# A weighted sum turned round: fp32 values as weights in strips of the array, with the low parts of the weights and of V left out and the splitting of the context moved between engines

### What does this kernel compute?

```python
x = x + xattn(layernorm(x), ctx, ctx)
x = x + attn(layernorm(x))
x = x + moe(layernorm(x))
...
def xattn(xq, xk, xv):      # xq 1x128x256, xk = xv = ctx 1x12544x256
    q, k, v = proj(xq, Wq), proj(xk, Wk), proj(xv, Wv)     # 16 heads of 16
    dot = scaling * jnp.einsum('bmhf,bnhf->bhmn', q, k)
    attn = jax.nn.softmax(dot, axis=-1)
    out = jnp.einsum('bhmn,bnhf->bmhf', attn, v)
    return jnp.einsum('bmhf,ehf->bme', out, Wo_hf) + bo
```

### What does the change do?

The weighted sum is turned round. V of one head, 16 columns and the ones, is now the stationary side (128 keys by 17), and the 128 columns of weights_f move, both in plain fp32; the output of a head lies in a strip of 32 rows of o_ps[0], and consecutive heads take different strips. No low part of the weights and no second or third part of V is made. ScalarE's copy of V is the only one, now in fp32. VectorE makes ctx_lo, which GpSimd made. After the loop the heads' outputs are copied out, their denominators spread over the strip by a matmul with a constant, and the quotient goes into four fp32 matmuls with a padded wo_sb, in place of a transposition and two matmuls.

```diff
@@ -46,9 +46,8 @@
 PR = 2 * HD
 Q4 = 4
 HH = H // 2
-VP = 3
-VC = VP * HD + 1
-VS = VC + 1
+VC = HD + 1
+NT = P // PR
 NSLOT = 3
 KROWS = slice(0, NSLOT * PR)
 ONE_ROWS = slice(NSLOT * PR, P)
...
@@ -84,6 +83,9 @@
         "eye": (r[:, None] - NSLOT * PR == np.arange(H)),
         "slot": np.broadcast_to(np.arange(E * EW), (P, E * EW)),
+
+        "spread": (r[:, None] == r[None, :] // PR * PR + HD),
+        "den": (r[:, None] % PR == HD),
     }
     assert all(parts[k].shape[1] == n for k, n in CONST.items())
     return np.concatenate([parts[k].astype(np.float32) for k in CONST], axis=1)
@@ -112,7 +114,7 @@
         m1_sb = sb("m1_sb", [P, E, KT, F])
-        wo_sb = sb("wo_sb", [P, KT, D])
+        wo_sb = sb("wo_sb", [P, H // NT, D])
         w1_sb = sb("w1_sb", [P, KT, 3 * D])
         w2_sb = sb("w2_sb", [P, KT, D])
         wg_sb = sb("wg_sb", [P, KT, E])
...
@@ -150,15 +153,13 @@
         wq_sb = before.enter_context(nc.sbuf_tensor("wq_sb", [P, KT, NSLOT * D], F32))
         before.close()
         weights_f = [ssb(f"weights_f{i}", [P, HH * T]) for i in range(4)]
-        weights_lo = [ssb(f"weights_lo{i}", [P, HH * T], FP16) for i in range(4)]
         kst = [ssb(f"kst{i}", [P, NPAIR, GC * CH], F32R) for i in range(2)]
         ctx_f = [ssb(f"ctx_f{i}", [P, KT, CH]) for i in range(2)]
         ctx_hi = [ssb(f"ctx_hi{i}", [P, KT, CH], F32R) for i in range(RING)]
         ctx_lo = [ssb(f"ctx_lo{i}", [P, KT, CH], F32R) for i in range(RING)]
         k_hi = [ssb(f"k_hi{i}", [P, KT, GC * CH], F32R) for i in range(2)]
         k_lo = [ssb(f"k_lo{i}", [P, KT, GC * CH], F32R) for i in range(2)]
-        v_st = [ssb(f"v_st{i}", [P, KEYT, H, VS], BF16) for i in range(RING)]
-        v_rest = ssb("v_rest", [P, KEYT * D])
+        v_st = [ssb(f"v_st{i}", [P, KEYT, H, VC]) for i in range(RING)]
         q_st = ssb("q_st", [P, NPAIR, 2, T], F32R)
         wk_hi = ssb("wk_hi", [P, KT, D], F32R)
         wk_lo = ssb("wk_lo", [P, KT, D], F32R)
...
@@ -355,8 +351,15 @@
             if c == 0:
                 sp.dma_start(c_sb[:, EARLY:], consts[:, EARLY:]).then_inc(pro("rows"), 16)
-                for dst, src in ((wo_sb, wo), (w1_sb, w1), (w2_sb, w2), (wg_sb, wg)):
+                for dst, src in ((w1_sb, w1), (w2_sb, w2), (wg_sb, wg)):
                     sp.dma_start(dst[:, :, :], src).then_inc(pro("rows"), 16)
+            if c == 2:
+                sp.wait_ge(pro("wo_zero"), 1)
+                for j in range(NT):
+                    for odd in range(2):
+                        row = P // 2 * odd + HD * j
+                        sp.dma_start(wo_sb[PR * j:PR * j + HD, odd::2, :], wo[row:row + HD, :, :])\
+                          .then_inc(pro("rows"), 16)
             if c == 1:
                 sp.dma_start(b1c_sb[:, :], b1c).then_inc(pro("rows"), 16)
                 for dst, src in ((bo_sb, bo), (b1v_sb, b1v), (b2_sb, b2)):
@@ -391,23 +394,11 @@
                     expert_load(sp, c.it)
             chunks(sp, body)
-        def pool_ctx_lo(pool, s, c, k):
+        def dve_ctx_lo(dve, s, c, k):
             b = c.ring(k)
-            pool.wait_ge(s("ctx_hi"), c.n(k + 1))
-            nc.gpsimd.tensor_tensor(ctx_lo[b][:, :, :], ctx_f[c.parity(k)][:, :, :], ctx_hi[b][:, :, :].bitcast(F32),
+            dve.wait_ge(s("ctx_hi"), c.n(k + 1))
+            nc.vector.tensor_tensor(ctx_lo[b][:, :, :], ctx_f[c.parity(k)][:, :, :], ctx_hi[b][:, :, :].bitcast(F32),
                                     ALU.subtract).then_inc(s("ctx_lo"), 1)
-
-        def pool_values(pool, s, c, k):
-
-            b = c.ring(k)
-            rest = v_rest[:, :].rearrange("p (t h d) -> p t h d", t=KEYT, h=H)
-            pool.wait_ge(s("v_rest"), c.n(k + 1))
-            nc.gpsimd.tensor_tensor(v_st[b][:, :, :, HD:2 * HD], rest,
-                                    zero[:, :].unsqueeze(2).unsqueeze(3).to_broadcast([P, KEYT, H, HD]),
-                                    ALU.add).then_inc(s("v_mid"), 1)
-            pool.wait_ge(s("v_mid"), c.n(k + 1))
-            nc.gpsimd.tensor_tensor(v_st[b][:, :, :, 2 * HD:3 * HD], rest, v_st[b][:, :, :, HD:2 * HD],
-                                    ALU.subtract).then_inc(s("v_ready"), 1)
         def pool_rstd(pool, s):
@@ -421,33 +412,13 @@
             nc.gpsimd.memset(kst[b][ONE_ROWS, :, cols].bitcast(F32), 1.0).then_inc(pro("cleared"), 1)
             pool.wait_ge(pro("cleared"), n)
-        def pool_pass(pool, s, first):
-            c = Chunk(0)
-            pool_ctx_lo(pool, s, c, 0)
-            if first:
-                pool_rstd(pool, pro)
-            pool_ctx_lo(pool, s, c, 1)
-            if first:
-                pool.wait_ge(s("ctx_lo"), 2)
-                pool_ones(pool, 0, slice(0, CH), CLEARED + 2)
-            pool_ctx_lo(pool, s, c, 2)
-            if first:
-                pool.wait_ge(s("ctx_lo"), 3)
-                pool_ones(pool, 1, slice(0, GC * CH), CLEARED + 3)
-            pool_ctx_lo(pool, s, c, 3)
-            pool_values(pool, s, c, 0)
-            pool_ctx_lo(pool, s, c, 4)
-            pool_values(pool, s, c, 1)
-            if first:
-                pool.wait_ge(s("v_ready"), 2)
-                pool_ones(pool, 0, slice(CH, GC * CH), CLEARED + 4)
-
-            def body(c):
-                if c.has(AHEAD + 1):
-                    pool_ctx_lo(pool, s, c, AHEAD + 1)
-                if c.has(2):
-                    pool_values(pool, s, c, 2)
-            chunks(pool, body)
+        def pool_first(pool):
+            pool_rstd(pool, pro)
+            pool.wait_ge(pro("rstd"), 1)
+            pool_ones(pool, 0, slice(0, CH), CLEARED + 2)
+            pool_ones(pool, 1, slice(0, GC * CH), CLEARED + 3)
+            pool_ones(pool, 0, slice(CH, GC * CH), CLEARED + 4)
+            nc.gpsimd.memset(wo_sb[:, :, :], 0.0).then_inc(pro("wo_zero"), 1)
         def pe_keys(pe, s, c, k, m):
@@ -471,7 +442,7 @@
             if t == 0:
                 pe.wait_ge(s("ctx_lo"), c.n(k + 1))
                 if c.has(k - 1):
-                    pe.wait_ge(s("v_rest"), c.n(k))
+                    pe.wait_ge(s("v_ready"), c.n(k))
             n = 0
             for src, w in ((ctx_hi, wv_hi), (ctx_hi, wv_lo), (ctx_lo, wv_hi)):
                 for e in range(KT):
@@ -502,15 +473,15 @@
             t, half = i // 2, i % 2
             b = c.ring(0)
-            pe.wait_ge(s("weights_lo"), Q4 * c.n(0) + (i + 1))
+            pe.wait_ge(s("weights"), Q4 * c.n(0) + (i + 1))
             if i == 0:
                 pe.wait_ge(s("v_ready"), c.n(1))
-            hi = hi_view(weights_f[i][:, :])
             for h in range(HH):
-                for w in (hi, weights_lo[i][:, :]):
-                    mm = nc.tensor.matmul(o_ps[half][:, h * VS:h * VS + VC], w[:, h * T:(h + 1) * T],
-                                          v_st[b][:, t, half * HH + h, 0:VC], start=False, stop=False,
-                                          skip_group_check=True)
+                head = half * HH + h
+                row, g = PR * (head % NT), head // NT
+                mm = nc.tensor.matmul(o_ps[0][row:row + VC, g * T:(g + 1) * T], v_st[b][:, t, head, :],
+                                      weights_f[i][:, h * T:(h + 1) * T], start=False, stop=False,
+                                      skip_group_check=True)
             mm.then_inc(s("weighted"), 1)
         def pe_max(pe, s, n0, nk):
@@ -547,7 +518,7 @@
         def pe_pass(pe, s, first):
-            for half in [0, 1] * (WARM if first else 1):
+            for half in [1, 0] * (WARM if first else 1):
                 nc.tensor.matmul(o_ps[half][:, :], zeros[:, 0:P], zeros[:, :], start=True, stop=False,
                                  skip_group_check=True)
             c = Chunk(0)
@@ -648,7 +619,7 @@
             if c.has(k - RING):
                 act.wait_ge(s("weighted"), Q4 * c.n(k - RING + 1))
             nc.scalar.activation(v_st[b][:, :, :, 0:HD], v_ps3.rearrange("p t (h d) -> p t h d", h=H),
-                                 ACT.Copy).then_inc(s("v_hi"), 1)
+                                 ACT.Copy).then_inc(s("v_ready"), 1)
         def act_weights(act, s, c, i):
             act.wait_ge(s("scores"), Q4 * c.n(0) + (i + 1))
@@ -700,21 +671,6 @@
             nc.vector.tensor_tensor(k_lo[b][:, :, c.cols(k)], k_ps3, k_hi[b][:, :, c.cols(k)].bitcast(F32),
                                     ALU.subtract).then_inc(s("k_lo"), 1)
-        def dve_values(dve, s, c, k):
-            b = c.ring(k)
-            dve.wait_ge(s("v_hi"), c.n(k + 1))
-            if c.has(k - 1):
-                dve.wait_ge(s("v_ready"), c.n(k))
-            nc.vector.tensor_tensor(v_rest[:, :].rearrange("p (t h d) -> p t h d", t=KEYT, h=H),
-                                    v_ps3.rearrange("p t (h d) -> p t h d", h=H), v_st[b][:, :, :, 0:HD],
-                                    ALU.subtract).then_inc(s("v_rest"), 1)
-
-        def dve_weights(dve, s, c, i):
-
-            dve.wait_ge(s("weights"), Q4 * c.n(0) + (i + 1))
```

(98 more changed lines are left out.)

### What did one profiled run look like?

The page is one execution under the profiler, slowest core; times in us unless marked ns, Lnnn a source line. Parts: engine busy times, 40 slices in busy tenths (PEclk is TensorE's granted clock), DMA queues, the critical chain, the costliest instruction groups (busy, mean ns, idle before and its releaser), DMA issues.

```text
span 479.5 us, 13640 instructions
## 1 busy us (share of the span) xinstructions
PE 406.4 (85%) x5465; PEld 368.0 (77%) x5467; DVE 427.3 (89%) x371; ACT 279.9 (58%) x359; POOL 290.9 (61%) x170
## 2 busy tenths in 40 slices
PE   7497989888998898899888988998898889747797
PEld 4497979888888797789777987897888878634344
DVE  4947999999999999999999999999999999973622
ACT  3326767766767576568575766675676767530010
POOL 5538567686768676867677676768676866600000
PEclk9858989999989999899999899998998999987999
DMA  5165876449638756577487476674973555009800
GB/s 192 44 155 131 236 170 147 116 102 253 154 83 207 175 135 180 122 168 211 87 234 153 103 203 153 140 206 92 220 189 79 127 133 129 8 5 357 344 2 12
DMA packets 25378, 71.42 MB, mean 149 GB/s; under 512 B 6144, under 2 KB 7040, under 8 KB 23296
## 3 DMA queue, kind: packets, MB, share of 16 engines
q1 hardware_dynamic: 18576, 58.63, 47.7%
q10 hardware_dynamic: 6768, 12.32, 9.4%
HBM read 33.05 MB, written 0.13 MB: 69 GB/s over the span
## 4 chain that ended last, share of the span: by engine, by line
DVE 33%; issue 25%; POOL 21%; PE 13%; ACT 5%; ACTq 2%; DVEq 1%; DMA 1%; POOLq 0%; SPq 0%
DVE weights_lo L715 22%; POOL ctx_lo L397 10%; POOL v_st L405 9%; ACT weights_f L657 5%; DVE v_rest L708 3%; PE k_ps L462 3%; POOL v_st L409 2%; DVE k_lo L700 2%; DVE kst L642 2%; ACTq L334 2%; PE s_ps L1153 2%; PE s_ps L497 1%; PE k_ps L1172 1%; PE s_ps L1106 1%; PE o_ps L511 1%
## 5 line engine op out<-in xcount | busy, mean ns | idle before, releaser
L715 DVE TENSOR_TENSOR weights_lo<-weights_f 128x1024 f16<-128x1024 f32 x196 | 333.3, 1736 | 6.7 <-ACT weights_f L657 4.3
L657 ACT ACTIVATE weights_f<-s_ps 128x1024 f32<-128x1024 f32 x196 | 200.1, 1025 | 124.5 <-POOL ctx_lo L397 67.5
L405 POOL TENSOR_TENSOR v_st<-v_rest,zero 128x512 bf16<-128x512 f32 x49 | 78.5, 1602 | 115.3 <-DVE v_rest L708 115.3
L497 PE MATMUL s_ps<-q_st,kst 128*128 128x256 f32 x784 | 135.6, 297 | 0.2
L497 PEld LDWEIGHTS s_ps<-q_st,kst 128*128 128x128 f32 x784 | 109.1, 195 | 0.9 <-issue 0.4
L397 POOL TENSOR_TENSOR ctx_lo<-ctx_f,ctx_hi 128x512 fp32r<-128x512 f32 x49 | 104.0, 2122 | 9.3 <-ACT ctx_hi L600 9.2
L511 PE MATMUL o_ps<-v_st,weights_f 128*128 128x49 bf16 x1568 | 100.5, 186 | 8.2 <-DVE weights_lo L715 6.8
L409 POOL TENSOR_TENSOR v_st<-v_rest,v_st 128x512 bf16<-128x512 f32 x49 | 97.3, 1987 | 3.8
L511 PEld LDWEIGHTS o_ps<-v_st,weights_f 128*128 128x128 bf16 x1568 | 86.8, 98 | 16.5 <-DVE weights_lo L715 10.8
L511 PE MATMUL o_ps<-v_st,weights_lo 128*128 128x49 bf16 x1568 | 98.4, 184 | 0.0
L462 PE MATMUL k_ps<-ctx_hi,wk_hi 128*128 128x256 f32 x196 | 47.3, 326 | 48.8 <-POOL ctx_lo L397 41.6
(11 more groups left out here) (133 smaller groups left out, 331.8 us busy)
## 6 DMA issues: line engine op xcount, KB each, us to landing
kst<-k_hi SPq DMA_DIRECT2D x192, 128.0 KB, 3.9
m_sb<-in_m SPq DMA_DIRECT2D x16, 1024.0 KB, 5.6
kst<-k_lo SPq DMA_DIRECT2D x96, 128.0 KB, 3.7
ctx_f<-in_ctx_t ACTq DMA_DIRECT2D x47, 256.0 KB, 3.4
wq_sb<-in_wq SPq DMA_DIRECT2D x1, 768.0 KB, 5.7
w_sb<-in_w SPq DMA_DIRECT2D x1, 768.0 KB, 5.3
ctx_f<-in_ctx_t SPq DMA_DIRECT2D x2, 256.0 KB, 4.3
m_sb<-in_wk SPq DMA_DIRECT2D x1, 256.0 KB, 3.0
```

Source lines behind the costliest of these rows:

```text
L405: nc.gpsimd.tensor_tensor(v_st[b][:, :, :, HD:2 * HD], rest, zero[:, :].unsqueeze(2).unsqueeze(3).to_broadcast([P, KEYT, H, HD]), ALU.add) ...
L497: mm = nc.tensor.matmul(s_ps[half][:, j * 2 * T:(j + 1) * 2 * T], kst[b][:, p, key0:key0 + P], q_st[:, p, :, :].rearrange("p a q -> p (a q ...
L657: nc.scalar.activation(weights_f[i][:, :], s_ps[i % 2][:, :], ACT.Exp).then_inc(s("weights"), 1)
L715: nc.vector.tensor_tensor(weights_lo[i][:, :], weights_f[i][:, :], hi_view(weights_f[i][:, :]), ALU.subtract).then_inc(s("weights_lo"), 1)
```

### How long did it take before?

| what | value |
|---|---|
| time, median of 3 runs | 482.49 us (482.37 to 482.68) |
| profiled execution's span | 479.5 us |
| busy: TensorE, VectorE, ScalarE, GpSimd | 406.4 (85%), 427.3 (89%), 279.9 (58%), 290.9 (61%) us |
| VectorE, TensorE, ScalarE busy between 200 and 300 us | 99.32, 88.75, 67.88 us |
| first and last start of an exponential (L657, 196 of them) | 35.8 and 424.2 us |
| first and last start of a weights_lo (L715) | 36.8 and 425.5 us |
| mean granted clock of TensorE | 0.947 of full speed |
| mean of one v_rest (L708, VectorE, 128x512 fp32) between 100 and 440 us | 0.678 us |
| kst fills: issue of 8 and then 4 DMAs, once in two chunks | 5.21 and 2.43 us |

### What happened to the run time?

Run time went down by 9.6%.

The changed kernel takes 435.97 us (median of 4 runs, 434.18 to 436.83), the kernel before 482.43 us beside it: a ratio of 0.9041, with a 95% interval of 0.9009 to 0.9072. The profiled span fell from 479.5 to 432.4 us.

The account below looks back on a forecast made before the run. It took VectorE to bound the kernel before at 7.9 us a chunk and TensorE the changed one at 7.1 us: 482.5 - 39 + 1, about 444 us, with a range of 428 to 468.

Parts of the forecast that it names:

- VectorE sets the pace of the loop: Loop of the kernel before: VectorE's 196 weights_lo subtractions take 333.3 us; the exponentials run at 7.9 us a chunk.
- Four strips run at once: Weighted sum on TensorE: consecutive 17-row matmuls in different strips of 32 overlap, four at a time, as in the epilogue's expert matmuls.
- the strongest way to the other side: Weighted sum: 17-row strips do not overlap, 32 matmuls take 7 us, a chunk 12 us, the kernel about 680 us; slower 0.07.
- 0.07 us a weighted matmul, 2.2 us a chunk: Weighted sum on TensorE: straight line through two epilogue matmul sizes, for 32 matmuls of 128 columns; perhaps 2.8 us a chunk.
- 49 times 0.8 us is 39 us less: Loop's 49 chunks: each falls from 7.9 to 7.1 us, 39 us less in all.
- The turn into the output projection gives back about 1 us: After the loop: the longer way from weighted sum to output projection adds about 1 us.
- The prologue unchanged: Before the loop: the prologue's time was taken to stay the same.

### Why was the prediction right, and where its terms were off?

The forecast was 444 us (428 to 468); the kernel takes 435.97 us.

**The main cause.** VectorE set the pace before, at 8.16 us a chunk and busy in 99.32 of 100 us, and the change took the four subtractions a chunk that make the weights' low parts (333 us in all) off it. TensorE then sets the pace, at 7.17 us, and is busy in 100.00 of 100 us. With half of the weighted matmuls left out the half chunk fell from 3.59 to 3.15 us, which shows that TensorE is the limit. With ctx_lo, the context's low part, put back on GpSimd the pace stayed 7.17 us and the kernel took 437.4 us; so the move of ctx_lo brought nothing measurable, and the gain comes from lifting VectorE's load.

**"VectorE sets the pace of the loop": right, but why it did was missed.** The forecast counted the 333.3 us of weights_lo, the subtractions that make the weights' low parts, as the price of the work. Of the 49 between 200 and 300 us, the 12 that started with GpSimd idle took 1.21 us. The 37 that met a GpSimd operation at their start took 1.57 to 2.28 us and ended 1.03 to 1.13 us after that operation: they waited for it. In the kernel before with GpSimd idle in the loop (V's two small parts left at zero, ctx_lo added to VectorE) every weights_lo took 1.21 to 1.23 us, and the kernel 413.64 us. So about 99 of the 333 us were collisions. Without them the old weighted sum, with the weights' low parts and all 49 columns of V moving, is faster than the new one; what that run saves on GpSimd is the making of V's small parts, which would have to find a place that does not collide. The Trainium skill, "SBUF — State Buffer", section "Who interferes with whom", says that a VectorE instruction with two SBUF inputs contends with a GpSimd instruction that reads SBUF. The trace agrees: weights_lo, with both operands in SBUF, was held up, and k_lo, with one operand in PSUM, took 0.68 to 0.69 us in all its 49 executions before. In the run with ctx_lo on GpSimd and no weights_lo, GpSimd's ctx_lo took 1.28 us in place of 2.24 us.

**"Four strips run at once": right.** The forecast named as the strongest way to the other side that strips with 17 rows do not overlap, at about 680 us. With the eight matmuls of a group in one strip, where none can overlap by strips, a weighted matmul took 0.20 us and the kernel 645.14 us. So strips with 17 of their 32 rows in use do overlap. Taking each strip twice in a row cost nothing that can be told (435.54 us). The Trainium skill, "TensorEngine Tiling (Array Packing)", section "Tiling Modes", says that different tiles can load weights and multiply in parallel; the trace agrees, 16 matmuls in 1.00 us against 3.18 us in one strip.

**"0.07 us a weighted matmul, 2.2 us a chunk": slightly low.** It is 0.054 us at the margin (0.43 us for eight), plus about 0.32 us for each block of 16. Two blocks a chunk make 2.37 us, and the chunk 7.17 us against the 7.1 us forecast. The Trainium skill, "TensorEngine Tiling (Array Packing)", section "Tiling Modes", also says that a change of tiling mode drains TensorE; the 0.32 us fits this, but no run here changed the number of switches alone. The old orientation cost less: in the kernel before with GpSimd idle in the loop a chunk was 6.7 us at a full TensorE.

**"49 times 0.8 us is 39 us less": the step that missed by most.** The 7.9 us a chunk came from the first and last exponential, and that mean takes in the last chunks, which have no keys or values to make; the 7.1 us set against it was a steady pace. The steady pace before was 8.16 us, so the gain is 0.98 us a chunk. From first to last exponential the time fell by 47.9 us, not 39.

**"The turn into the output projection gives back about 1 us": too little.** From the end of the weighted sum (the start of den_ok, a check of the sums) to the start of x it took 9.55 us before and takes 13.87 us: 4.3 us more. About 1.0 us of it is that check, which now reads 128 by 512 values in place of twice 128 by 8. Most of the rest is a reciprocal of 128 by 128 and its product four times in a row, where before two reciprocals of 128 by 8 took 0.20 us each. First two lines of before, then the timeline after:

```profile
427.56 0.24 DVE L916 TENSOR_SCALAR den_ok<-o_ps 128x8 f32<-128x8 f32 x2 [0.83 <-PE o_ps L511]
...
437.11 0.42 DVE L960 TENSOR_TENSOR x<-k_ps,x_sb 128x256 f32<-128x256 f32 x1 [2.30 <-PE k_ps L1082]
```

```profile
375.49 0.69 DVE L868 TENSOR_SCALAR den_ok<-o_ps 128x512 f32<-128x512 f32 x1 [24.47 <-PE o_ps L482]
...
383.11 0.96 DVE L905 RECIPROCAL rden<-s_ps 128x128 f32<-128x128 f32 x1 [3.40 <-PE s_ps L1026]
384.10 0.29 DVE L907 TENSOR_TENSOR xa_t<-o_sb,rden 128x128 f32<-128x128 f32 x1
384.31 0.95 DVE L905 RECIPROCAL rden<-s_ps 128x128 f32<-128x128 f32 x1
...
387.68 0.29 DVE L907 TENSOR_TENSOR xa_t<-o_sb,rden 128x128 f32<-128x128 f32 x1
...
389.36 0.43 DVE L910 TENSOR_TENSOR x<-k_ps,x_sb 128x256 f32<-128x256 f32 x1 [1.38 <-PE k_ps L1030]
```

**"The prologue unchanged": 2.6 us off, and not shown to be the change's.** The first exponential starts at 33.2 us, not 35.8. Four casts of k_hi into kst on VectorE took 2.33 us in place of 6.49 us, but that does not explain it: in the run with half of the weighted matmuls, whose prologue is the changed kernel's, they took 2.34 us, and the first exponential started at 35.8 us all the same. Three more runs with this prologue started it at 32.0, 33.6 and 33.8 us. What goes with the start is TensorE's mean granted clock between 20 and 30 us: 1.00 of full speed at 32.0 us, 0.83 at 33.2, 33.6 and 33.8 us, 0.55 at 35.8 us, and 0.54 in the kernel before. So these 2.6 us look like a matter of the executions compared; no run varied the prologue's clock alone.

The errors lay on both sides. In the profiled executions 8.9 us more than forecast were gained between the first and the last exponential and 2.6 us before the first, and 2.4 us more were given back behind the last (3.4 us in all, as the last chunk's end is shorter). That the forecast came within 8 us owes a little to this. The steady pace and the reciprocals' shapes could both be read before the run.

### What carries over to other kernels?

Look at the shortest and the longest of a group, not at its mean alone: where one instruction takes anything from 1.21 to 2.28 us, look for what runs when the long ones start. Taking that away can be worth more (482 to 414 us here) than removing the instruction (436 us). Take a pace from steady chunks, not from the first and last start of a whole loop. Before a product is turned round, price both orientations on TensorE, with entering the strips and with the reciprocals whose shape changes with it. Before a difference in a prologue is put down to a change, look at the granted clock there, and at other runs with the same prologue.

### What did the runs show of the hardware?

- VectorE's subtraction of two SBUF operands and GpSimd's elementwise operations took turns: of 49 subtractions of 128 by 1024, those that started with GpSimd idle took 1.21 us, the others 1.57 to 2.28 us, each ending 1.03 to 1.13 us after the GpSimd operation that it met. GpSimd's subtraction of 128 by 512 had a median of 2.24 us beside them and 1.28 us without them. VectorE's subtraction with one operand in PSUM took 0.68 to 0.69 us throughout.
- fp32 matmuls with 17 output rows and 128 moving columns take 0.054 us each at the margin when strips alternate (a block of 16 takes 1.00 us, and 1.02 us with each strip twice in a row), and 0.20 us when a strip is taken eight times in a row; with 128 output rows they take 0.22 us.
- A reciprocal of 128 by 128 fp32 out of PSUM takes 0.95 us on VectorE, the product of the same size 0.29 us.
